# Decoder layer on one core: latent scores made once with tokens on partitions, split pieces for scores and the remote product, setup in pieces, new orders

### What does this kernel compute?

```python
# attention: local windowed attention (16 heads of 16) mixed by a gate with attention over 64 pooled latents
qkv = x @ qkv_w + qkv_b                       # window of 128, strictly past keys
local = local_attention(heads(q), heads(k), heads(v))
pooled = x.reshape(B, 64, 4, D).mean(axis=2)  # chunks of 4 tokens
rq = heads4(x @ rq_w + rq_b)                  # 4 latent heads of 16
rk, rv = split(pooled @ rkv_w + rkv_b)
lscores = einsum('bhsd,bhld->bhsl', rq, rk) * 0.25
lscores = where(lat_allowed, lscores, NEG)    # latents of chunks before the token's own
lattn = where(any_allowed, softmax(lscores), 0)
lat_out = einsum('bhsl,bhld->bhsd', lattn, rv)
remote = lat_out @ rout_w + rout_b
gate = sigmoid(local @ gl_w + remote_h @ gr_w)
x = layernorm(x + (gate * local + (1 - gate) * remote_h) @ out_w + out_b)
# cross attention over layernorm(ctx), with layernorm(x) as queries, then a +-1 weight FFN
x = layernorm(x + softmax(q @ k.T / 16) @ v @ Wo + bo)
x = layernorm(x + clip(x @ sign(w).T * scale + bias, -100, 100))
```

### What was edited?

The latent scores are made once, with tokens on partitions, in three float32r products' worth of pieces laid out as two stacked contractions (high and rest of the queries against the high keys in one matmul of 128 rows, high queries against the low keys in a second of 64). Their maximum is taken from the same bank, eight exponentials take it as bias and give the row sums, the shares are normalised on GpSimd, turned by TensorE, and multiplied so that the latent output comes out already turned. The remote product uses split pieces with the bias as two more rows. The bias of the two token products is added by one matmul of 512 columns. The maxima of the local scores go to their rows by two transfers within SBUF in place of a round trip through DRAM. The setup is cut into pieces placed between other jobs, with its products in the probability banks, and the first waits are for two loads rather than ten. The minus-mean operations go, one subtraction moves from VectorE to GpSimd, and every engine's order is new, with a pipeline of five turns (`T.at(4)`).

```diff
-SU = 1 + 3 * NG
+SU = 3 * NG
...
-        rqT = sb("rqT", [LD, S])
+        rqT = sb("rqT", [P, S], F32R)
...
@@ sync engine
-                sp.dma_start(max_dram[q.p], negmaxT[:, :]).then_inc(max_out, 16)
-                sp.wait_ge(max_out, 16 * q.b + 16)
-                sp.dma_start(qs[q.p][SR:SR + 2, :, :],
-                             max_dram[q.p].rearrange("(n h) s -> n h s", n=2)).then_inc(max_in, 16)
+                for n in range(2):
+                    sp.dma_start(qs[q.p][SR + n:SR + n + 1, :, :],
+                                 negmaxT[n * H:(n + 1) * H, :]).then_inc(max_in, 16)
@@ gpsimd
+            def latent_keys(q):
+                wait_apart(pool, (rk_parts, 2 * q.b + 2))
+                blocks = [LD, LH, NL]
+                pool.tensor_tensor(rk_lo[:, :], rk_sum[0:LD, :], rk_hi[0:LD, :].bitcast(F32), ALU.subtract
+                                   ).then_inc(rk_split, 1)
+                pool.tensor_tensor(rk_blocks[0][:, :, :], rk_hi[:, :].bitcast(F32).unsqueeze(1).to_broadcast([P, LH, NL]),
+                                   headrow[:, :].unsqueeze(2).to_broadcast([P, LH, NL]), ALU.mult).then_inc(rk_blocked, 1)
...
+            def latent_shares(q):
+                wait_apart(pool, (latinv_ready, 2 * q.b + 2))
+                shares = latprob[:, :, :, :].rearrange("p k h l -> p (k h) l")
+                pool.tensor_tensor(shares, shares, latinv[:, :].unsqueeze(2).to_broadcast([P, NT * LH, NL]), ALU.mult
+                                   ).then_inc(latprob_ready, 1)
...
+            def set_apart(q):
+                wait_apart(pool, (read["remote1"], q.b + 1), (read["heads1"], q.b + 1))
+                pool.tensor_tensor(apart[:, :, :], local[:, :, :], remote_out[:, :, 0:D], ALU.subtract
+                                   ).then_inc(apart_ready, 1)
@@ vector
             def latents(q):
...
-                dve.tensor_scalar(rqT[:, :], src[0:LD, 0:S], rqb[:, 0:1], None, ALU.add)
...
+                dve.scalar_tensor_tensor(rqT[LD:P, :], src[LD:P, 0:S], rqb[LD:P, 0:1], rqT[LD:P, :].bitcast(F32),
+                                         ALU.add, ALU.subtract).then_inc(read["latents"], 1)
+            def latent_max(q):
+                dve.wait_ge(done["latscores"], q.b + 1)
+                dve.tensor_reduce(latmax[:, :], dense("latscores")[:, :].rearrange("p (h l) -> p h l", l=NL), AX_X,
+                                  ALU.max, negate=True).then_inc(latmax_ready, 1)
@@ scalar
             def latent_exp(q):
-                act.wait_ge(done["latscores"], q.b + 1)
-                act.activation(latprob[:, :, :], dense_bank[JOB["latscores"] % DENSE_BANKS][:, :].rearrange(
-                    "p (n q) -> p n q", n=2), ACT.Exp, scale=LOCAL_SCALE).then_inc(read["latscores"], 1)
+                act.wait_ge(latmax_ready, q.b + 1)
+                bank = dense_bank[JOB["latscores"] % DENSE_BANKS]
+                for n in range(NT * LH):
+                    act.activation(latprob[:, n // LH, n % LH, :], bank[:, n * NL:(n + 1) * NL], ACT.Exp,
+                                   bias=latmax[:, n:n + 1], accum_out=latsum[:, n:n + 1]).then_inc(latexp_done, 1)
@@ tensor
             def latent_scores(q):
-                pe.matmul(out[:, :], identb[:, :], masklT[:, :, :], start=True, stop=False)
-                for n in range(2):
-                    pe.matmul(out[:, n * S:(n + 1) * S], rk_blocks[:, 2 * n:2 * n + 2, :], rqT[:, :],
-                              start=False, stop=False)
-                    mm = pe.matmul(out[:, n * S:(n + 1) * S], pick[:, n, :, :], latmaxT[:, :],
-                                   start=False, stop=(n == 1))
+                pe.matmul(out[:, :], identb[:, :], maskl[:, :, :, :], start=True, stop=False)
+                for k in range(NT):
+                    at = slice(k * S, (k + 1) * S)
+                    pe.matmul(out[:, at], rqT[:, token_tile(k)], rk_blocks[0][:, :, :], start=False, stop=False)
+                    mm = pe.matmul(out[:, at], rqT[0:LD, token_tile(k)], rk_blocks[1][:, :, :],
+                                   start=False, stop=(k == NT - 1))
+            def latent_shares_turned(q):
...
+                        mm = pe.transpose(out[:, n * S + k * P:n * S + (k + 1) * P],
+                                          latprob[:, k, 2 * n:2 * n + 2, :], ident[:, :])
             def latent_out(q):
-                for k in range(NT):
+                for copy in range(2):
                     for n in range(2):
-                        at = (2 * k + n) * w
-                        mm = pe.matmul(out[:, at:at + w], latprob[:, n, token_tile(k)], rv_blocks[:, n, :, :],
-                                       start=True, stop=True)
+                        at = copy * LD + n * 2 * HD
+                        mm = pe.matmul(out[at:at + 2 * HD, 0:S], rv_blocks[q.p][:, n, :, :].rearrange("p j d -> p (j d)"), latprobT[:, n, :],
+                                       start=True, stop=True)
             def remote(q, k):
-                pe.matmul(out[:, 0:RN], ones3[:, :], brow[:, 0:RN], start=True, stop=False)
-                pe.matmul(out[:, 0:RN], latT[rows, :], wrout[rows, :], start=False, stop=True
+                pe.matmul(out[:, 0:RN], latT[:, token_tile(k)], wremote[:, :], start=True, stop=False)
+                pe.matmul(out[:, 0:RN], latT_rest[:, token_tile(k)], wremote_rest[:, :], start=False, stop=True
                           ).then_inc(done[name], 1)
             def token_product(q, name, ready, count, lhs, rhs, bias=None):
+                if bias is not None:
+                    pe.matmul(out[:, :], ones3[:, :], brow[:, bias:bias + D].unsqueeze(1).to_broadcast([PARTS, NT, D]),
+                              start=True, stop=False)
                 for n in range(NT):
-                    if bias is not None:
-                        pe.matmul(out[:, cs], ones3[:, :], brow[:, bias:bias + D], start=True, stop=False)
...
             def turn(T):
-                max_unit(T.at(0), 0)
-                ffn_transposed(T.at(3))
-                attention_out(T.at(2))
-                context_values(T.at(2))
-                max_transposed(T.at(0), "latmaxT", latmaxb, 2 * LH, latmax_step)
-                set_up(T.at(0))
-                ffn(T.at(3))
...
+                scores(T.at(2), 1, 1)
+                scores(T.at(2), 1, 2)
+                latents(T.at(1))
+                multiply_queries(T.at(1))
+                heads(T.at(2), 0, 0, 4)
+                scores(T.at(2), 2, 0)
+                x1_transposed(T.at(3))
...
+                cross_out(T.at(3))
+                turn_weights(T.at(0), 0, 2)
+                max_transposed(T.at(1))
+                queries_keys(T.at(0), 1)
+                ffn(T.at(4))
+                scores(T.at(1), 0, 0)
+                mixed_transposed(T.at(2))
+                scores(T.at(1), 0, 1)
+                turn_weights(T.at(0), 2, 3)
+                fold_columns(T.at(0))
+                scores(T.at(1), 0, 2)
+                values(T.at(0), 0)
+                scores(T.at(1), 1, 0)
+                attention_out(T.at(2))
+                remote(T.at(1), 0)
```

More of the change, by code:

```diff
@@ L196, in decoder_layer @@
         headsT = wT[:, 0:2, :, :].rearrange("p w k n -> p (w k) n")
-        rqT = sb("rqT", [LD, S])
[L198 to L208, removed]
+        rqT = sb("rqT", [P, S], F32R)
+        rk_sum = sb("rk_sum", [P, NL])
+        rk_hi = sb("rk_hi", [P, NL], F32R)
+        rk_lo = sb("rk_lo", [LD, NL], F32R)
+        rk_blocks = [sb("rk_blocks_hi", [P, LH, NL], F32R), sb("rk_blocks_lo", [LD, LH, NL], F32R)]
+        rv_blocks = [sb(f"rv_blocks{n}", [P, 2, 2, HD]) for n in range(2)]
+        latmax = sb("latmax", [P, NT * LH])
+        latprob = sb("latprob", [P, NT, LH, NL])
+        latprobT = sb("latprobT", [P, 2, S])
+        latsum = sb("latsum", [P, NT * LH])
+        latinv = sb("latinv", [P, NT * LH])
+        latT = sb("latT", [P, S], F32R)
+        latT_rest = sb("latT_rest", [LD + 2, S], F32R)
         headsum = sb("headsum", [P, NT, H])
@@ L220, in decoder_layer @@
         y1 = sb("y1", [P, NT, D])
+        brow_in = y1[0:1, :, :].rearrange("p k d -> p (k d)")
+        brow_rest = local[0:1, :, :].rearrange("p k d -> p (k d)")
+        remote_row = apart[0:1, 0, :]
+        remote_bias = [remote_out[0:1, n, :] for n in range(NT)]
         x1 = sb("x1", [P, NT, D])
@@ L456, in move_bias_rows @@
                     sp.dma_start(brow[:, :], brow_dram).then_inc(brow_in_place, 16)
+                    for n in range(NT):
+                        sp.dma_start(wremote_rest[LD + n:LD + n + 1, :].bitcast(F32),
+                                     remote_bias[n]).then_inc(brow_in_place, 16)
             @per_batch
@@ L521, in _ @@
                 const(pool.memset(vx[n][:, :, :, SUM:SUM + 1], 1.0))
-            for n in range(2):
-                select(pick[:, n, :, :], ALU.not_equal, [[-1, 2], [0, NL]], -LH - 2 * n, 1, 1.0)
```

(77 more changed lines are left out.)

516 lines of the change are left out of this document (273 added, 243 removed).

### Where does the old version spend its time?

One profiled execution on the slowest core, in us unless ns is written; L12 is line 12 of the kernel. 1 busy time (PEld: TensorE's weight loads), 2 busy tenths in 40 slices (PEclk: granted clock), 3 DMA queues, 4 the chain that ended last, 5 costly groups with the idle time before them and its releaser, 6 DMA issues. The chain is left out here.

```text
span 744.0 us, 15864 instructions
## 1 busy us (share of the span) xinstructions
PE 661.7 (89%) x5341; PEld 504.3 (68%) x5402; DVE 569.0 (76%) x1472; ACT 306.5 (41%) x774; POOL 333.0 (45%) x407
## 2 busy tenths in 40 slices
PE   1687699999999999999999999999999999987652
PEld 1564557677777777777777777877777777756552
DVE  4765357688888888888888889898888888785632
ACT  1100334454535353535454445444454545354220
POOL 4510325254545445463535454554545545434231
PEclk9867879899999999999999999999999999999775
DMA  7500607051424325151607070707070514210000
GB/s 176 160 25 2 195 2 210 1 170 42 152 61 140 87 89 138 58 166 36 188 16 208 5 219 1 223 0 223 1 211 13 174 36 135 78 42 30 1 27 15
DMA packets 53320, 69.85 MB, mean 94 GB/s; under 512 B 6521, under 2 KB 49920, under 8 KB 50178
## 3 DMA queue, kind: packets, MB, share of 16 engines
q1 hardware_dynamic: 49900, 68.97, 32.1%
q10 hardware_dynamic: 3382, 0.39, 0.4%
HBM read 39.72 MB, written 29.63 MB: 93 GB/s over the span
## 5 line engine op out<-in xcount | busy, mean ns | idle before, releaser
L818 DVE TENSOR_REDUCE negmax<-max_bank 128x2 f32<-128x512 f32 (+1 forms) x192 | 127.2, 683 | 32.5 <-PE max_bank L1451 18.0
L557 POOL TENSOR_SCALAR_AFFINE_SELECT wg<-wg 128x1024 f32<-128x1024 f32 x32 | 35.0, 1093 | 85.2 <-ACT wg L1070 85.2
L1070 ACT ACTIVATE wg<-prob_bank 128x512 f32<-128x512 f32 x96 | 55.7, 598 | 37.9 <-PE prob_bank L1361 26.4
L557 POOL TENSOR_SCALAR_AFFINE_SELECT wqkv_in<-wqkv_in 128x1024 f32<-128x1024 f32 x32 | 41.0, 1280 | 54.6 <-ACT wqkv_in L1070 53.2
L576 POOL TENSOR_SCALAR u_hi<-wq_in 128x512 fp32r<-128x512 f32 x16 | 9.9, 619 | 119.5 <-ACT wq_in L1095 119.5
L1070 ACT ACTIVATE wqkv_in<-prob_bank 128x512 f32<-128x512 f32 x96 | 55.6, 597 | 17.8 <-PE prob_bank L1356 12.8
L1457 PE MATMUL max_bank<-ks,qs 96*128 96x256 bf16 x256 | 51.0, 281 | 3.4 <-issue 2.4
L567 POOL TENSOR_SCALAR part<-qk_rest 128x512 bf16<-128x512 f32 x32 | 19.7, 617 | 71.7 <-issue 62.0
L1356 PE MATMUL prob_bank<-qs,ks 99*128 99x256 bf16 x256 | 44.8, 277 | 3.1 <-DMA qs<-max_dram 3.0
L774 DVE SCALAR_TENSOR_TENSOR qk_rest<-dense_bank,qkb,part 128x256 f32<-128x256 f32 x64 | 27.9, 479 | 19.3 <-ACT part L1090 19.2
L1275 PE MATMUL dense_bank<-xT_hi,wqk_hi 128*128 128x256 f32 x128 | 39.8, 311 | 2.0 <-DVE pooledT L886 2.0
(11 more groups left out here) (276 smaller groups left out, 2208.8 us busy)
## 6 DMA issues: line engine op xcount, KB each, us to landing
stack_dram<-part SPq DMA_DIRECT2D x32, 384.0 KB, 3.5
qs<-stack_dram SPq DMA_DIRECT2D x16, 768.0 KB, 6.0
ks<-stack_dram SPq DMA_DIRECT2D x16, 768.0 KB, 8.3
stack_dram<-part SPq DMA_DIRECT2D x32, 256.0 KB, 3.6
x_in<-in_x_dram SPq DMA_DIRECT2D x16, 256.0 KB, 2.7
stack_dram<-part SPq DMA_DIRECT2D x32, 128.0 KB, 3.1
x_res<-in_x_dram SPq DMA_DIRECT2D x16, 256.0 KB, 3.6
out_dram<-wtmp SPq DMA_DIRECT2D x16, 256.0 KB, 2.9
```

Source lines behind the costliest of these rows:

```text
L557: pool.affine_select(out=near, in_=near, compare_op=ALU.is_gt, fill=0.0, base=0, pattern=[[0, 2 * GROUP], [1, P]], channel_multiplier=-1). ...
L818: dve.tensor_reduce(dst, src, AX_X, ALU.max, negate=True).then_inc(max_read, 1)
L1070: act.activation(dst, src, ACT.Exp, scale=LOCAL_SCALE).then_inc(exp_done, 1)
```

### How fast was the old version?

| | |
|---|---|
| median of 3 runs | 747.91 us (747.56 to 751.64) |
| the profiled execution | 745.7 us, span 744.0 us |
| TensorE matmul busy | 661.7 us (89%) |
| VectorE busy | 569.0 us (76%) |
| ScalarE busy | 306.5 us (41%) |
| GpSimd busy | 333.0 us (45%) |
| first wait of TensorE, for the query bias row | 14.9 us |
| turn in the steady stretch: latent out's matmuls run from 79.8 to 662.1 us, 15 turns | 38.8 us |
| 640 us to the end (drain): TensorE busy | 69.4 of 104.0 us |

### Faster or slower?

Faster: a run takes 5.4% less time than it did.

The kernel after took 707.97 us (median of four runs, 706.83 to 712.38) against 749.24 us before: a ratio of 0.946 (95% interval 0.941 to 0.951), 41 us less, beside the forecast of 698 us with a range of 682 to 718. The profiled execution took 712.4 us with a span of 710.4 us. TensorE was busy for 612.0 us (661.7 before), VectorE 535.5 (569.0), ScalarE 355.6 (306.5), GpSimd 430.7 (333.0).

A forecast was written before the change was run, and what follows sets the result against it. The prediction took TensorE time per batch to bound the kernel: 747.9 us, less 45 for the turns and 6 for the setup, plus 1 for the longer pipeline, gave 698 us, range 682 to 718.

The forecast's parts named there:

- TensorE is the limit, so what counts is TensorE time per batch: Steady stretch: TensorE matmuls busy 492 of 500 us, VectorE 432; TensorE should still be the limit after the change.
- 2.9 us less per batch: TensorE work per batch: 7.2 us of fp32 groups gone, 1.4 us less small work, 5.7 us of new products.
- the three latent groups: Latent scores (made twice), latent out and remote on TensorE: 7.2 us per batch go, 2.6 and 3.1 us come.
- small work: TensorE's mask, pick, turn and bias matmuls per batch, some gone, some new: estimated 1.4 us less, at 0.2 to 0.4 each.
- I take 2.8 us of it for 16 turns, 45 us: Of the 2.9 us saved per batch on TensorE, 2.8 us shorten each of 16 turns, 45 us in all.
- 6 us for the setup: Setup in pieces fills a stretch where ScalarE and GpSimd stand still and the clock is 0.67: 6 us less.
- 1 us back for the longer pipeline: The longer pipeline was to add 1 us to the kernel's time.
- The way to slower: Latent chain across engines within one turn and new orders make queues wait: 3.8 us per turn, about 758 us; slower 0.06.

### Why was the prediction right, and which of its steps were not?

**The measured outcome.** The change took 41 us off 749 us. The main cause is TensorE's time, chiefly for the latent attention: its busy time fell from 38.2 to 35.2 us per turn (one batch's worth of work), and the turn from 38.85 to 36.9 us. With only the latent score and remote products made plain fp32 again in the new kernel, the time went back up to 736.15 us, 25 to 28 us more than the two medians of the new kernel, 707.97 and 711.05. That is an upper bound, as the new layout has more of these products than the old one. The second cause is the setup: put back into one block, the new kernel took 727.98 us, 17 to 20 us more. The two add up to slightly more than the whole, so neither is an exact share. The new order was not tested alone.

**"TensorE is the limit, so what counts is TensorE time per batch": right, with a condition that the prediction did not have.** In the old kernel, norm statistics over fewer features took 1.8 us of VectorE's work off each turn and left the turn at 38.7 us (744.39 us in all, 3.9 us less, of which 1.8 are one disturbed turn that did not recur). The same old kernel with the latent score and remote products read as single rounded operands, 1.4 us less TensorE work per turn, had turns of 37.5 us where nothing else happened. Yet that kernel took 756.74 us, 9 us more than before. In ten of its turns a masking instruction of GpSimd met VectorE's subtraction of the local and the remote output and held it, 1.62 in place of 0.68 us. Such a turn took 39.1 us at full clock, and behind four of these waits the granted clock fell, which made three turns of 43.2 us and one of 40.4. With the statistics shortened as well the subtraction was held in no turn, a full turn took 37.6 us on average, and the kernel took 729.07 us. So time taken off TensorE pays only as long as it does not move VectorE and GpSimd into each other's way. In the new kernel that subtraction is GpSimd's own.

**"2.9 us less per batch": the sum was right by luck, its terms were not.** Busy time fell by 3.0 us per turn. The forecast had 1.5 us from the three latent groups (7.2 gone, 5.7 come) and 1.4 us from small work. Measured it was 2.0 for the groups, so about 1.0 for the rest: one term too small and one too large. The terms came from mean durations, and pipelined matmuls overlap. Measured from each start to the next start in one steady turn, the plain fp32 score products took 2.31 us and the new ones 1.34; remote took 1.30 us, or 1.73 with its bias rows, which the forecast counted as small work, and then 0.52. Latent out fell from 0.81 to 0.57 us, where the forecast had it grow from 2.1 to 3.1: the eight records of 391 ns, on four groups of 32 output rows, overlap, as this line of the kernel after shows (eight in 0.64 us from the first start to the last end):

```profile
317.36 0.64 PE L1603 MATMUL dense_bank<-latprobT,rv_blocks 128*32 128x256 f32 x8
```

By the Trainium skill, "TensorE: Matmul & The Clock Gate", section "Why this matters for your kernels", products whose outputs start at partitions 0, 32, 64 and 96 land in distinct column groups and run concurrently. The trace agrees: 71 ns from start to start, where products of 256 columns with 128 output rows start every 120 ns:

```profile
329.13 0.28 PE L1368 MATMUL dense_bank<-xT_hi,wqk_hi 128*128 128x256 f32 x1
329.25 0.28 PE L1368 MATMUL dense_bank<-xT_lo,wqk_hi 128*128 128x256 f32 x1
```

**"I take 2.8 us of it for 16 turns, 45 us": mis-sized, the largest miss.** The turn fell by 2.0 us, not 2.8 (by 1.8 us against the old turns without the one of 40.5 us), and over 15 intervals the gain was 21.6 us: the first and the last turns are not full and gained less. About 1.0 us per turn came back as a wait of TensorE for the mixed heads. On the new kernel's timeline, the subtraction that moved to GpSimd holds VectorE for 0.27 us, and then GpSimd's next operation stretches VectorE's product from 0.69 to 1.34 us:

```profile
328.08 1.30 POOL L651 TENSOR_TENSOR apart<-local,remote_out 128x512 f32<-128x512 f32 x1 [4.08 <-DVE local L920]
...
329.49 0.52 DVE L936 TENSOR_SCALAR gate_e<-gate_e 128x32 f32<-128x32 f32 x1 [0.27 <-POOL apart L651]
...
330.06 1.17 POOL L583 TENSOR_TENSOR part<-qk_rest,part 128x512 bf16<-128x512 f32 x1
330.43 1.34 DVE L941 TENSOR_TENSOR apart<-apart,gate 128x512 f32<-128x512 f32 x1
```

These two are 0.9 us. The last instruction of the chain gives 0.3 back (0.69 against 0.98 us before), and from the mark to the end of the mixed heads the chain takes 4.5 us against 3.9. So they can be a part of the wait of 1.0 us but are not shown to be its cause: moving the subtraction back was not tried. Moving the waiting job later in TensorE's order changed nothing (710.80 against 711.05 us): the waits went to other jobs. So the wait cannot be had back by shifting that one job. Less VectorE work did not remove it either: with the statistics shortened in the new kernel it was 15.1 us in 15 turns, against 14.2 in 14. What holds the last 1.7 us of idle time per turn stays open.

**"6 us for the setup": mis-sized.** The first batch reached its gate 15.9 us earlier. The first wait is shorter by 5.3 us (9.6 against 14.9), as it needs two loads and not ten; it stayed at 9.7 us with the setup put back into one block, which moved the first gate from 101.3 to 119.9 us. The rest came from setup work that fills idle time: between 40 and 60 us TensorE is busy for 18.6 us at clock 1.00, where it was busy for 15.2 at 0.67.

**"1 us back for the longer pipeline": mis-sized.** The end took 3.9 us more in one profiled execution of the new kernel and 6.1 in the other. With GpSimd adding the negated mean in place of subtracting the mean, the end was 1 to 3 us shorter and the time 5 us lower.

**The way to slower** was priced at 3.8 us of new waits per turn. The waits grew by 1.1 us per turn (from 0.6 to 1.7), and they were not where the forecast looked: no wait of TensorE for a step of the latent chain was longer than 0.3 us, while the regular one was for the mixed heads.

The sum of the forecast was 50 us. In the profiled spans the middle gave 23 us less than forecast, the start 10 us more and the end 3 us less, 33.6 us in all; by the medians it was 41. That the time lay in the range is in part luck, because the start and the middle missed in opposite directions.

### What carries over to other kernels?

When a change makes a kernel slower, compare its single turns before blaming the load of an engine. Busy time and waits of any engine always add up to the turn, so that sum names no limit; what names it is a turn that gets shorter when the engine has less to do. Work taken off one engine also moves the starts of the others, and two instructions that begin to hold each other up can cost more than was saved. Look at the lengths of the same instruction over all turns: one that is not always the same shows it. Price matmuls from start to start, not by the mean length of a record, above all where several small outputs run side by side.

### What did the runs show of the hardware?

- VectorE operations with two SBUF inputs and GpSimd operations hold each other up nearly whole: the same VectorE subtraction took 0.68 us when it started 0.1 us ahead of GpSimd's mask, which then took 1.53 us, and 1.61 us when it started 0.02 us behind, with the mask at 1.09. A turn was 1.6 us longer for it.
- One wait of TensorE of 1.8 us was followed in three turns by a granted clock of 0.50 in place of 1.00 for about 10 us, and such a turn took 43.2 in place of 39.1 us; in a fourth the fall lasted about 3 us and the turn took 40.4. In other turns the same wait had no such effect.
- Eight plain fp32 records with 256 columns and 32 output rows each, on four groups of output rows, started every 71 ns, while 256-column products with 128 output rows started every 120 ns.
- GpSimd's normalisation took 564 to 580 ns when it added a negated mean and 1229 to 1261 ns when it subtracted the mean read from the interleaved moments. The two differ in the operation and in the layout of the scalar; which of them costs was not separated.
